# Causal attention: one ring of three score banks and four output tiles, each waited for on its own store

**Profiler page.** One profiled execution on the slowest core, in us unless ns is written; L12 is line 12 of the kernel. 1 busy time (PEld: TensorE's weight loads), 2 busy tenths in 40 slices (PEclk: granted clock), 3 DMA queues, 4 the chain that ended last, 5 costly groups with the idle time before them and its releaser, 6 DMA issues. The chain is left out here.

```text
span 2028.6 us, 39917 instructions
## 1 busy us (share of the span) xinstructions
PE 1718.0 (85%) x10124; PEld 1019.4 (50%) x10125; DVE 1364.7 (67%) x3896; ACT 1033.7 (51%) x2062; POOL 542.6 (27%) x700
## 2 busy tenths in 40 slices
PE   5774399999987995999999999868277899999987
PEld 3443144444445663655565555558244455555544
DVE  3554377777744775989999899735343678877745
ACT  0222166666663555999999999824121122222221
POOL 0001212121123530222122113056066212211066
PEclk8887599999998997999999999979589899999988
DMA  3999645455526764233324443268221111111174
GB/s 127 195 218 206 130 80 103 90 99 94 95 38 208 240 217 127 66 98 96 96 62 97 97 101 72 44 217 291 72 89 55 53 57 57 53 56 57 44 221 152
DMA packets 427896, 231.72 MB, mean 114 GB/s; under 512 B 286820, under 2 KB 401900, under 8 KB 427756
## 3 DMA queue, kind: packets, MB, share of 16 engines
q1 hardware_dynamic: 406452, 162.23, 33.1%
q0 software_dynamic: 21376, 68.70, 11.7%
HBM read 150.69 MB, written 79.76 MB: 114 GB/s over the span
## 5 line engine op out<-in xcount | busy, mean ns | idle before, releaser
L683 DVE CUSTOM_DVE_ANT_0 xa_neg<-xa_sc,kx_bias 128x512 f32<-128x512 f32 x512 | 337.2, 687 | 59.5 <-PE xa_sc L638 51.8
L730 ACT ACTIVATE xa_prob<-xa_neg,xa_nmax 128x512 f32<-128x512 f32 x512 | 352.3, 722 | 24.3 <-DVE xa_nmax L683 21.3
L648 PE MATMUL xa_ptp<-k_ident,xa_prob 128*128 128x128 f32 x2048 | 312.5, 275 | 3.0 <-ACT xa_prob L730 1.9
L648 PEld LDWEIGHTS xa_ptp<-k_ident,xa_prob 128*128 128x128 f32 x2048 | 249.4, 141 | 65.3 <-issue 19.8
L991 DVE CUSTOM_DVE_ANT_0 sa_neg<-sa_sc,kf_causal 128x128 f32<-128x128 f32 (+3 forms) x512 | 232.5, 488 | 71.3 <-PE sa_sc L925 64.1
L1025 ACT ACTIVATE sa_pT<-sa_st 128x512 f32<-128x512 f32 (+3 forms) x512 | 204.6, 439 | 132.9 <-PE sa_st L953 93.6
L2028 PE MATMUL ex_hp<-xk_w,ex_xgT 128*128 x576 | 260.8, 596 | 0.0
L638 PE MATMUL xa_sc<-xa_ks,xa_qs 96*128 96x512 bf16 x512 | 197.4, 386 | 26.7 <-DMA xa_ks<-scratch_parts 26.6
L716 ACT COPY xa_pT<-xa_ptp 128x512 f32<-128x512 f32 x320 | 183.5, 574 | 0.0
L925 PE MATMUL sa_sc<-sa_ks,sa_qs 96*128 96x128 bf16 (+3 forms) x512 | 154.4, 314 | 19.4 <-DMA sa_ks<-scratch_parts 17.8
L2028 PEld LDWEIGHTS ex_hp<-xk_w,ex_xgT 128*128 128x128 f32 x576 | 104.5, 192 | 104.4 <-issue 104.4
(11 more groups left out here) (242 smaller groups left out, 2927.5 us busy)
## 6 DMA issues: line engine op xcount, KB each, us to landing
scratch_qkv<-ps_qkv SPq DMA_DIRECT2D x32, 384.0 KB, 3.4
scratch_parts<-ps_parts POOLq DMA_DIRECT2D x32, 384.0 KB, 3.5
scratch_parts<-pc_parts POOLq DMA_DIRECT2D x32, 384.0 KB, 2.7
scratch_ys<-ex_ysb SPq DMA_DIRECT2D x72, 128.0 KB, 1.7
ps_src<-scratch_qkv SPq DMA_DIRECT2D x128, 64.0 KB, 3.3
kx_mask<-in_mask_Bx1xSxS_ik_dram SPq DMA_DIRECT2D x8, 1024.0 KB
rt_raw<-in_L_ffn_w_dram SPq DMA_DIRECT2D x16, 512.0 KB
sa_qs<-scratch_parts SPq DMA_DIRECT2D x32, 192.0 KB, 2.9
```

The source lines that it names most:

```text
L648: last = nc.tensor.transpose(ptp[:, i % NPT, kt * P:(kt + 1) * P], prob[:, i % NP_, kt * P:(kt + 1) * P], k["ident"][:])
L683: nc.vector.tensor_tensor_reduce(out=neg[:, j % NA], in0=sc[:, bank_of(j)], in1=bias[:, t], scale=-1.0, scalar=HUGE, op0=ALU.add, op1=ALU. ...
L730: nc.scalar.activation(prob[:, j % NP_], neg[:, j % NA], ACT.Exp, bias=nmax[:, j % NM:j % NM + 1], scale=-1.0).then_inc(prob_done, 1)
```

**Old kernel.**

| what | value |
|---|---|
| time before, median of 3 runs | 2025.82 us (2025.5 to 2032.26) |
| profiled execution, its own time | 2030.44 us |
| its span in the trace | 2028.6 us |
| TensorE busy over the span | 1718.0 us, 85% |
| VectorE busy | 1364.7 us, 67% |
| ScalarE busy | 1033.7 us, 51% |
| GpSimd busy | 542.6 us, 27% |
| score maxima, L991, x512 | 232.5 us busy, 71.3 us idle before them |
| exponentials, L1025, x512 | 204.6 us busy, 132.9 us idle before them |

**Task.**

```python
def _L0_attn_ref(inputs, W_qkv, b_qkv, W_out, b_out):
    x = inputs @ W_qkv + b_qkv
    x = x.reshape(Bv, HEADS, Sv, -1)
    q, k, v = jnp.split(x, 3, axis=-1)
    scale = (2 * HIDDEN) ** (-0.5)
    qk = jnp.einsum('bhse,bhte->bhst', q, k) * scale
    mask = jnp.triu(jnp.full((Sv, Sv), -jnp.inf, dtype=qk.dtype), k=1)
    attn = jax.nn.softmax(qk + mask, axis=-1)
    sa = jnp.einsum('bhst,bhte->bhse', attn, v).reshape(Bv, Sv, -1)
    return sa @ W_out + b_out
...
x = x + _L0_attn_ref(_layernorm(x, axis=-1), ...)
x = x + _L0_xattn_ref(_layernorm(x, axis=-1), ctx_1024, ...)
x = x + _L0_ffn_ref(_layernorm(x, axis=-1), ...)
```

**Patch.** The two banks `st` and the bank `misc` become one ring of three banks, `ring`. In each quad 18 uses go round it: 16 units of transposed scores, the maximum rows (ahead of unit 6) and the turned output (behind unit 15). TensorE waits for the exponential of the unit that held the bank before, which is two or three units back; unit 2 waits for VectorE's division, and unit 8 for ScalarE's copy of the maximum rows. The output has four tiles, one for each quad of a batch, each with a semaphore of its own store; GpSimd no longer waits for earlier stores, and VectorE waits for the store of the same tile one batch before. The products with the values move from units 2, 5, 8, 11 to 1, 4, 7, 10, the copy to `oT` from unit 13 to 11, and the division from unit 1 of the fourth quad behind to unit 0 (the drain at the end is one quad longer in code for it, and the second batch is unrolled ahead of the loop).

```diff
@@ -751,9 +751,10 @@
 
     with ExitStack() as c:
         s = Scope(nc, c, "sa")
-        NSC, NST, DEPTH = 4, 2, NS * HD
+        NSC, DEPTH = 4, NS * HD
         QU = QUAD * TT
-        PV_AT, LAST = (2, 5, 8, 11), 4
+        PV_AT, LAST = (1, 4, 7, 10), 3
+        MAX_AT, KEEP_AT = 6, 11
         NC = 3
         qs = s.sb("qs", [DEPTH + NC, NQUAD, QUAD, S], BF16)
         ks = s.sb("ks", [DEPTH + NC, NQUAD, QUAD, S], BF16)
@@ -767,18 +768,17 @@
         pT = s.sb("pT", [P, 2, QUAD, TT, S])
         oT = s.sb("oT", [P, S])
         rsum = s.sb("rsum", [P, TT, QUAD])
-        o = s.sb("o", [P, 2, QUAD * TT, HD])
+        o = s.sb("o", [P, NQUAD, QUAD * TT, HD])
         sc = s.ps("sc", [P, NSC, S])
-        st = s.ps("st", [P, NST, S])
+        RING = 3
+        ring = s.ps("ring", [P, RING, S])
         acc = s.ps("acc", [P, S])
-        misc = s.ps("misc", [P, S])
         q_in, k_in, v_in = ([s.sem(f"{n}{i}") for i in range(NQUAD)] for n in ("q_in", "k_in", "v_in"))
-        o_out = [s.sem(f"o_out{i}") for i in range(2)]
+        o_out = [s.sem(f"o_out{i}") for i in range(NQUAD)]
         (ones_done, later_0, later_done, sc_done, neg_done, m_step, mparts_done, mp_done, mrow_done, m_in, st_done,
          exp_done, pv_done, oT_done, oturned, rsum_done, o_done) = (s.sem(n) for n in (
             "ones_done", "later_0", "later_done", "sc_done", "neg_done", "m_step", "mparts_done", "mp_done",
             "mrow_done", "m_in", "st_done", "exp_done", "pv_done", "oT_done", "oturned", "rsum_done", "o_done"))
-        o_free = s.sem("o_free")
         parts = scratch["parts"]
         vrows = scratch["qkv"].rearrange("(b q n p) f -> b q p n f", b=B, q=NQUAD, p=P)
         orows = scratch["o"].rearrange("r (c e) -> (r c) e", e=HD).rearrange("(b q n p) e -> b q p n e", b=B, q=NQUAD, p=P)
@@ -787,10 +787,19 @@
 
             def run(eng):
                 emit(eng, 0, range(UNITS), True)
-                with eng.Fori(1, B) as b:
+                emit(eng, 1, range(UNITS), False)
+                with eng.Fori(2, B) as b:
                     emit(eng, b, range(UNITS), False)
-                emit(eng, B - 1, range(UNITS, UNITS + LAST * QU), False)
+                emit(eng, B - 1, range(UNITS, UNITS + (LAST + 1) * QU), False)
             return run
+
+        def place_of(jj):
+
+            return (jj + (jj >= MAX_AT)) % RING
+
+        assert (QU + 2) % RING == 0
+        st = [ring[:, place_of(jj)] for jj in range(QU)]
+        max_rows, turned_o = ring[:, MAX_AT % RING], ring[:, (QU + 1) % RING]
 
         def lagging(q, n, first):
 
@@ -852,7 +861,6 @@
 
             @block.gpsimd
             def _(pool):
-                pool.sem_inc(o_free, 2)
                 nc.gpsimd.memset(v[:].rearrange("p q n e -> p (q n e)"), 1.0).then_inc(ones_done, 1)
                 pool.wait_ge(ones_done, 1)
                 nc.gpsimd.memset(ks[DEPTH:DEPTH + NC].rearrange("p q h s -> p (q h s)"), 1.0).then_inc(later_done, 1)
@@ -865,11 +873,7 @@
                 def store(b, q):
                     wait_apart(pool, k, o_done, b * NQUAD + q + 1)
                     pool.dma_start(orows[bass.ds(b, 1), q].rearrange("o p n e -> (o p) n e"),
-                                   o[:, q % 2]).then_inc(o_out[q % 2], 16)
-                    if not (isinstance(b, int) and b == 0 and q == 0):
-
-                        pool.wait_ge(o_out[(q - 1) % 2], (b * 2 + (q - 1) // 2 + 1) * 16)
-                        pool.sem_inc(o_free, 1)
+                                   o[:, q]).then_inc(o_out[q], 16)
 
                 def split_max(b, q):
 
@@ -909,8 +913,8 @@
                     turn(b)
                 for q in range(NQUAD):
                     store(B - 1, q)
-                for i in range(2):
-                    pool.wait_ge(o_out[i], 16 * (B * NQUAD // 2))
+                for q in range(NQUAD):
+                    pool.wait_ge(o_out[q], 16 * B)
 
             def pe_steps(pe, b, js, first):
                 for j in js:
@@ -925,13 +929,13 @@
                         nc.tensor.matmul(sc[:, j % NSC, 0:W], qs[0:DEPTH, q, h, t * P:(t + 1) * P],
                                          ks[0:DEPTH, q, h, 0:W], start=True, stop=True).then_inc(sc_done, 1)
                     mq = lagging(q, 1, first)
-                    if jj == 6 and mq is not None:
+                    if jj == MAX_AT and mq is not None:
 
                         pe.wait_ge(mparts_done, b * NQUAD + mq + 1)
-                        if not (first and q < LAST):
-                            pe.wait_ge(o_done, b * NQUAD + q - LAST + 1)
+                        if not (first and q < 2):
+                            pe.wait_ge(exp_done, b * UNITS + (q - 2) * QU + MAX_AT - RING + 1)
                         for t_ in range(TT):
-                            last = nc.tensor.matmul(misc[0:NC * QUAD, t_ * P:(t_ + 1) * P],
+                            last = nc.tensor.matmul(max_rows[0:NC * QUAD, t_ * P:(t_ + 1) * P],
                                                     mparts[:, t_].rearrange("p c h -> p (c h)"), k["identb"][:],
                                                     start=True, stop=True)
                         last.then_inc(mp_done, 1)
@@ -942,15 +946,26 @@
                             if first and i == 0:
                                 pe.wait_ge(later_done, 2)
                             pe.wait_ge(m_in, (b * NQUAD + iq + 1) * (16 * NC))
-                        if not (first and i < NST):
-                            pe.wait_ge(exp_done, b * UNITS + i - NST + 1)
+
+                            pe.wait_ge(mrow_done, b * NQUAD + min(q - 1, NQUAD))
+
+                        if jj == RING - 1:
+                            if not (first and q <= LAST):
+                                pe.wait_ge(o_done, b * NQUAD + q - LAST)
+                        elif jj == MAX_AT + RING - 1:
+                            if q <= NQUAD:
+                                pe.wait_ge(mrow_done, b * NQUAD + q)
+                        else:
+                            back = 2 if jj < RING - 1 or MAX_AT <= jj < MAX_AT + RING - 1 else 3
+                            if not (first and i < back):
+                                pe.wait_ge(exp_done, b * UNITS + i - back + 1)
                         keys = ks[:, iq % NQUAD, h, kt * P:(kt + 1) * P]
                         diag, rest = slice(kt * P, (kt + 1) * P), slice((kt + 1) * P, S)
-                        nc.tensor.matmul(st[:, i % NST, diag], k["identb"][:], later[:], start=True, stop=False)
-                        last = nc.tensor.matmul(st[:, i % NST, diag], keys, qs[:, iq % NQUAD, h, diag],
+                        nc.tensor.matmul(st[jj][:, diag], k["identb"][:], later[:], start=True, stop=False)
+                        last = nc.tensor.matmul(st[jj][:, diag], keys, qs[:, iq % NQUAD, h, diag],
                                                 start=False, stop=True)
                         if kt < TT - 1:
-                            last = nc.tensor.matmul(st[:, i % NST, rest], keys, qs[:, iq % NQUAD, h, rest],
+                            last = nc.tensor.matmul(st[jj][:, rest], keys, qs[:, iq % NQUAD, h, rest],
                                                     start=True, stop=True)
                         last.then_inc(st_done, 1)
                     pq = lagging(q, 3, first)
@@ -967,13 +982,14 @@
                                                     stop=kt == TT - 1, tile_position=(0, 32 * h))
                         if kt == TT - 1:
                             last.then_inc(pv_done, 1)
-                    if jj == 15 and pq is not None:
+                    if jj == QU - 1 and pq is not None:
                         pe.wait_ge(oT_done, b * NQUAD + pq + 1)
-                        pe.wait_ge(mrow_done, b * NQUAD + min(q, NQUAD))
+                        if q - 2 < NQUAD:
+                            pe.wait_ge(exp_done, b * UNITS + (q - 2) * QU + QU - RING + 1)
                         if not (first and pq == 0):
                             pe.wait_ge(o_done, b * NQUAD + pq)
                         for t_ in range(TT):
-                            last = nc.tensor.transpose(misc[:, t_ * P:(t_ + 1) * P], oT[:, t_ * P:(t_ + 1) * P],
+                            last = nc.tensor.transpose(turned_o[:, t_ * P:(t_ + 1) * P], oT[:, t_ * P:(t_ + 1) * P],
                                                        k["ident"][:])
                         last.then_inc(oturned, 1)
 
@@ -992,16 +1008,17 @@
                                                        in1=k["causal"][:, t, 0:W], scale=-1.0, scalar=HUGE,
                                                        op0=ALU.add, op1=ALU.min, accum_out=nmax[:, q, m:m + 1]
                                                        ).then_inc(neg_done, 1)
-                    pq = lagging(q, LAST, first)
-                    if jj == 1 and pq is not None:
+                    pq = lagging(q, LAST + 1, first)
+                    if jj == 0 and pq is not None:
 
```

(15 more changed lines are left out.)

**Outcome.** Change in run time: -1.6%.

| | before | after |
|---|---|---|
| median | 2025.66 us (4 runs) | 1995.77 us (4 runs, 1989.15 to 1997.61) |
| ratio | | 0.9839, 95% interval 0.9809 to 0.9869 |
| profiled execution, span | 2028.6 us | 1987.6 us |

A forecast was written before the change was run, and what follows sets the result against it. The prediction took a TensorE-ScalarE loop over two score banks to set the causal stage's pace, with no engine full. 2026 us minus 46 for shorter waits plus 10 given back made 1990 us, range 1968 to 2014 us.

The forecast's parts named there:

- no engine is full: Causal stage: VectorE and ScalarE work 43 and 39 us of 60; TensorE's 56 us contain modelled ends.
- a loop between TensorE and ScalarE: Causal stage: with two banks TensorE cannot write a unit's scores before the exponential two units back; divisions come every 11.1 us.
- the middle between two readings of the waits: Waits for exponential and copy to oT, 0.53 to 2.35 us a quad: 17 to 75 us over 32 quads, 46 taken.
- What was given back: Around maximum rows and turned output, units still look back two: about 0.3 us a quad lost, 10 us in all.
- The copy to oT: Weight loads' wait for this copy, now two units earlier: 7.5 us in 22 quads, 3.8 us by matmuls' modelled ends.
- VectorE's wait: VectorE's 1.65 us a quad for GpSimd's count goes, but VectorE has slack, so nothing is added.
- the other side that the prediction named: Maximum rows and output in the exponentials' path cost TensorE 0.5 us each use: about 2040 us; slower by over 0.5%: 0.07.

**Why the prediction was right, and what it did not see.**

**The main cause.** The change makes the kernel 29.9 us faster (2025.7 to 1995.8 us, ratio 0.9839, interval 0.9809 to 0.9869) because TensorE may write the transposed scores of a unit (16 units make a quad, which is four heads) while the exponentials of the two units ahead of it, on ScalarE, still read their banks. With the changed kernel held to two banks' depth, and all else as changed, it took 2015.3 us (ratio to before 0.9941, interval 0.9922 to 0.996): the third bank carries 19.5 us of the gain, and 23.6 of the 33.0 us by which the causal stage shrank. The weight loads of these scores waited 2.0 us a quad for the exponential before, 0.42 us after, and 2.0 us again at depth two (33.0 us in 180 us, in which some 17 quads pass).

**What bounds the stage.** The prediction said that no engine is full and that a loop between TensorE and ScalarE sets the pace. That held: a quad went from 11.0 to 10.1 us with the same work on every engine, and about 10.8 us when the ring was held to two banks' depth. The Trainium skill's page "Perfetto Trace Analysis", in its part on identifying performance opportunities, reads the same gap, repeated on the engine that should be full, as a possible sign that the next tile has no SBUF or PSUM (the memory of the banks) to be allocated in. The trace agrees: the gap repeated in each quad and shrank from 2.0 to 0.42 us a quad with one more bank for the scores.

**Where the bank came from.** The Trainium skill's page "PSUM — Partial Sum Buffer", in its specifications, lists eight banks for each partition, of 2 KiB (512 f32) each. Both kernels' tiles come to that: four score banks, two for transposed scores, the sum and `misc` before; four, three and the sum after. So the third bank was the one that the maximum rows and the turned output had used, and it had to be shared; no run here tried a ninth.

**The size of the gain.** The prediction took 46 us, the middle between two readings of the waits (17 us by the matmuls' modelled ends, 75 us by the weight loads), and gave back 10 us for the waits on the shared banks: a net gain of 36 us, to 1990 us. The medians gave 29.9 us (26.5 to 38.7 us by the interval) and the stage 33.0 us, so the net is not told apart from the forecast. Nothing spoke for the middle of two bounds that lie more than a factor of four apart, so that it came this near is in part luck.

**What was given back.** The prediction gave back 0.3 us a quad, because around the maximum rows and the turned output a unit still looks back two, and because two units wait for VectorE's division and for the copy of the rows. From 340 to 520 us, 18 quads, the waits show TensorE waiting neither for the division nor for the copy. But the turning of the output, which in the ring needs the exponential of unit 13, waited in each quad, and the unit 15 ahead of it as well. The waits of the changed kernel in this stretch (total us, times, longest us), and then one such place in the timeline (start us, us):

```profile
PEld sa_ring L992 <- issue: 3.7, 13, 0.3
...
PEld sa_ring L992 <- ACT sa_pT L1042: 1.4, 5, 0.3
```

```profile
447.84 0.10 PEld L964 LDWEIGHTS sa_ring<-sa_later,km_identb 128*128 128x128 bf16 x1 [0.42 <-ACT sa_pT L1042]
447.86 0.10 PEld L965 LDWEIGHTS sa_ring<-sa_qs,sa_ks 99*128 99x128 bf16 x1
448.24 0.42 PEld L992 LDWEIGHTS sa_ring<-k_ident,sa_oT 128*128 128x128 f32 x4 [0.29 <-issue]
```

The turning's loads waited 5.1 us in 18 quads, 0.28 us a quad. For five of them the view names the exponential, for 13 it names nothing; that these are the same wait is likely, not shown. With the places alone moved, where the turning has a bank of its own, its loads have no such row. As an estimate from these loads that is 9 us over 32 quads, near the 10 us. What the prediction did not name is unit 15: all 18 waits for the exponential that are left, 0.42 us each, stand there, though it looks back three. ScalarE's copy to `oT`, now at unit 11 (in this quad from 446.71 us, 0.58 us long), runs just ahead of the exponential that unit 15 waits for; that the copy's new place makes this wait was not tested apart.

**The copy to oT.** The prediction put the wait of the turning for this copy of the summed products into the same term as the exponential's. With the places of the value products and of the copy moved alone, the stage shrank by 6.1 us and the median by 3.9 us (ratio 0.9983, interval 0.9965 to 1.0): a small share, which the times do not separate from none. The wait for the copy went, but the matmuls' own wait for the exponential rose from 6.0 to 9.9 us in 180 us, so that with two banks the loop may have taken part of it back.

**VectorE's wait.** The prediction added nothing for the 1.65 us in each quad that VectorE waited for GpSimd's count, which says that an output tile has been stored and may be written again. As a part alone this was right: with four tiles in the kernel before, the time was 2023.5 us (ratio 0.999, interval 0.9974 to 1.0005), and VectorE waited for scores instead (46.3 us in 180 us, where it had waited 47.5 us for the two together).

**What the prediction did not see** is that the ring needs the four output tiles. It weighed their worth in the old layout, where the division reads a bank of its own. In the ring the output that VectorE's division reads holds a bank that unit 2 wants. With the ring and two tiles the kernel took 2057.4 us, 31.6 us slower than before and 61.6 us slower than with four tiles; TensorE then waited 1.56 us in each quad for the division, which waited for a store, at a granted clock of 0.92 instead of 1.00 in one stretch; the two were not taken apart. Of the other side that the prediction named, rows and output in the path of the exponentials at about 2040 us, the output's half is therefore a real mechanism, and it is the tiles that keep it off.

**What stays open.** Tiles and places alone give 1.2 and 6.1 us of the stage; with the ring at depth two they give 9.4 us together. The 2 us between are not explained; in that kernel two of the 16 units wait for the division and for the copy of the rows instead of an exponential, and the division stands one unit earlier, neither of which was tested apart. The small stretches outside the stage that differ between the two profiled executions (8 us) were not followed up.

**What to carry to other kernels.**

A wait that repeats on TensorE's weight loads and ends with the consumer of a bank can be shortened by one more bank (here from 2.0 to 0.42 us a quad), and a bank can be had by sending a short-lived use round the same ring. Price such a wait between the matmul rows' idle time and the weight loads' idle time: here the first gave 17 us, the second 75 us, and the stage gained 33 us. The distance between the starts of two matmuls, against the same pair without a wait, reads one wait more closely (0.34 us, where the two rows showed 0.19 and 0.52 us). Before a use joins a ring, look at how long it holds its bank: a wait on an engine with slack costs next to nothing (four tiles in the old layout: 2023.5 against 2025.8 us) until that engine holds a buffer that the pacing engine needs (two tiles in the ring: 61.6 us).

**What was not expected of the hardware.**

In the ring with two tiles, where TensorE stood still 1.6 us in each quad, the granted clock of the stage was 0.89, 0.92 and 0.97 in three stretches of 60 us, between its two levels of 1.2 and 2.4 GHz in the mean, while it was 1.00 in the same stretches before and after. This is the longest of four executions (2064.3 us, median 2057.4 us). The lower clock came with the stall, in stretches that ran at the full clock without it; no run here separates what the clock added to the stall.
